# A three-block decoder layer on one core: down projection on float16 parts, context masks on ScalarE, and new instruction orders

## Chip, cores and metric

The kernel runs on one core of a Trainium2 chip (trn2). The metric is device time in microseconds of one launch; three runs of the kernel before give a median of 391.01 us.

## The reference

The layer works on x of shape (32, 64, 256), 2048 tokens, in float32. Three blocks, each with a residual and a layernorm without weights:

```
x = layernorm(x + attn(x))          # 16 heads of 16, rope, ternary weights,
                                    # activations rounded to 255 steps per token
x = layernorm(x + xattn(x, ctx))    # 32 query heads of 8 over 8 key/value heads of ctx (32, 64, 64)
x = layernorm(x + ffn(x))
# ffn:
scores = sigmoid(x @ gate_w.T); top 2 of 8 experts
routed = sum over k of  (silu(s*x @ w1[e].T) * (s*x @ w3[e].T)) @ w2[e].T     # s = top score k
out    = routed + (silu(x @ ws1.T) * (x @ ws3.T)) @ ws2.T
```

Hidden size of each expert is 128. The kernel computes all nine experts (eight and the shared one) for every token and multiplies by a score that is zero for experts not chosen.

## The kernel before, in words

The 32 sequences are worked off as 16 tiles of 128 tokens (two sequences each, one token a partition). All weights are loaded once. Each engine has its instructions written out by hand, with semaphores between the engines: a few dozen calls for the first tiles, then a function `turn(t0, t1, ...)` whose arguments are the tiles at different stages of the layer (t0 the newest), run once for each tile, then the calls of the last tiles. The order of the calls in these lists is all that decides what stands behind what on an engine; there is no planner in the program.

PSUM has eight banks: PA0 and PA1 for self attention, PB0 and PB1 for cross attention, UP0 and UP1 for the up projections, TR for every transpose and the output projection, ACC for the down projection.

- Self attention: quantise (GpSimd), transpose, project q, k, v, rope on VectorE (L552) and GpSimd (L1474), float16 high and low parts of q and k, scores, maxima, exponents, probabilities, output.
- Cross attention: the context is scaled and split, cn and c_hi on ScalarE (L1129, L1132), c_part on GpSimd (L1445). `spread_context` (L625) multiplies c_part by four masks of heads into `cs`, four VectorE instructions of 256 float16 elements for each tile. x1 is split, transposed into stacks (L1729) and copied by ScalarE to xs (L1151). Scores (L1742), maxima (L631), exponents (L1759, L1761), probabilities (L1163), output (L1774).
- Feed-forward: x2 is transposed and split into float16 parts xTh and xTl. The up weights w1, w3, gate are multiplied on the chip by a power of two (so that their largest fits float16's range) and split, w13h on ScalarE (L1036), w13l on VectorE (L531). `up` (L1804) makes an expert pair of 512 columns from six float16 matmuls (the shared expert and the gate have 264 columns). ScalarE takes tanh (L1208), VectorE gates and multiplies (L696, L714) to hh, TensorE transposes hh (L1812) into TR, ScalarE copies the high part hTh (`h_high`, L1219), VectorE takes the low part hTl (`h_low`, L722).
- `down` (L1825): for each expert three matmuls of 256 columns, hTh by w2h, hTl by w2h, hTh by w2l, added up in ACC. All four are float32r here; the w2 parts come from a ScalarE cast (L1040) and a GpSimd difference (L1455). A tile has five steps, the shared expert alone (3 matmuls) and four pairs (6 matmuls each), 27 matmuls in all.
- `residual_c` (L729) adds 2 x ACC to x2, then statistics, a normalisation on ScalarE, and the store.

The scales of the up weights: `largest_w13` (L497) takes maxima of four chunks, TensorE transposes and spreads them (`gather_largest`, `spread_largest`, in bank UP1), `scales_w13` (L510 to L524) rounds the largest to a power of two. `keep_busy` (L1575) puts spare matmuls into the first tiles' gaps on TensorE.

## Time and profile before

| what | us |
|---|---|
| median of three runs | 391.01 |
| lowest and highest run | 388.27, 391.2 |
| the profiled execution, its own time | 390.59 |
| its span, first to last instruction | 388.8 |
| mean granted TensorE clock | 0.987 of full speed |

The span is what the profile's rows share out; some 1.8 us lie around it. TensorE's matmuls overlap: a row's mean is the time from the start of one to its modelled end, so the time that a group of them takes is read from the start of the group to the start of the next. The chain of waits does that: it follows the last instruction back, and each piece's length is the time that it alone accounts for. PE is TensorE, PEld its weight loads, DVE VectorE, ACT ScalarE, POOL GpSimd.

### The profile page before, as it was taken

What the parts mean: (1) busy time and instruction counts of PE and PEld (TensorE: products, weight loads), DVE (VectorE), ACT (ScalarE), POOL (GpSimd) and SP (SyncE); (2) the same over time, 40 slices, a digit from 0 to 9 for tenths busy, and PEclk for the clock granted to TensorE, in tenths of its full rate; (3) what the DMA queues carried; (4) which work ended last, traced back from release to release, by engine and by line L of the source; (5) the groups of instructions that cost most, each with busy time, mean ns of one, the idle gap of its engine ahead of it and who ended that gap; (6) DMA issues with size and microseconds to landing.
All of it is one profiled execution on the core that took longest, in us unless ns stands there. A gap on an engine that the chain in (4) does not pass through costs nothing.

```text
span 388.8 us, 14086 instructions
## 1 busy us (share of the span) xinstructions
PE 363.7 (94%) x5401; PEld 291.3 (75%) x5417; DVE 335.4 (86%) x1016; ACT 292.3 (75%) x702; POOL 166.3 (43%) x347
## 2 busy tenths in 40 slices
PE   8678777999999999999999999999999999999993
PEld 7666565777777878787878788777778787877752
DVE  7999988788888899898989898988898998977673
ACT  3347976779797979787888979797979788775551
POOL 2435075444535354436354544545354445241112
PEclk9999998899999999999999999999999999999998
DMA  8993000000000000000000000000000000000000
GB/s 288 323 391 132 3 2 2 5 2 3 2 16 3 16 3 15 3 16 3 15 3 2 17 2 16 4 16 2 16 3 17 3 15 3 17 3 16 0 16 28
DMA packets 7299, 13.98 MB, mean 36 GB/s; under 512 B 896, under 2 KB 5760, under 8 KB 6720
## 3 DMA queue, kind: packets, MB, share of 16 engines
q1 hardware_dynamic: 7232, 13.08, 9.6%
q8 instruction: 43, 0.70, 0.8%
q14 instruction: 24, 0.20, 0.2%
HBM read 10.98 MB, written 2.10 MB: 34 GB/s over the span
## 4 chain that ended last, share of the span: by engine, by line
PE 79%; DVE 4%; ACT 2%; issue 2%; POOL 1%; POOLq 0%; DVEq 0%; ACTq 0%
PE UP L1804 25%; PE ACC L1825 13%; PE PB L1774 8%; PE TR L1812 4%; PE PB L1742 4%; PE PB L1759 4%; PE PB L1761 4%; PE PA L1701 3%; PE PA L1672 2%; PE PB L1729 2%; PE PA L1690 2%; PE PA L1653 2%; PE PA L1688 1%; PE PA L1660 1%; PE PA L1631 1%
## 5 line engine op out<-in xcount | busy, mean ns | idle before, releaser
L1825 PE MATMUL ACC<-w2h,hTh 128*128 128x256 f32 x144 | 49.1, 341 | 0.2 <-DVE hTl L722 0.2
L1474 POOL TENSOR_TENSOR rope<-rope_c,rope_s 128x256 f32<-128x256 f32 x16 | 11.8, 737 | 86.8 <-DVE rope_s L552 86.8
L1804 PE MATMUL UP<-w13h,xTh 128*128 128x512 f16 (+1 forms) x160 | 45.1, 364 | 0.7 <-DVE hh L707 0.4
L1163 ACT ACTIVATE probsB<-PB,b_scale 128x512 f32<-128x512 f32 x64 | 43.5, 709 | 2.2 <-PE PB L1761 1.8
L1804 PE MATMUL UP<-w13h,xTl 128*128 128x512 f16 (+1 forms) x160 | 45.0, 363 | 0.0
L1804 PE MATMUL UP<-w13l,xTh 128*128 128x512 f16 (+1 forms) x160 | 44.8, 362 | 0.0
L1208 ACT ACTIVATE th<-UP,gate_s 128x128 f32<-128x128 f32 x128 | 39.0, 377 | 6.5 <-PE UP L1804 6.5
L631 DVE TENSOR_REDUCE mB<-PB 128x8 f32<-128x512 f32 x64 | 43.1, 686 | 0.2 <-PE PB L1742 0.2
L1219 ACT CAST hTh<-TR 128x256 fp32r<-128x256 f32 (+1 forms) x80 | 28.8, 360 | 18.6 <-PE TR L1812 17.3
L1825 PE MATMUL ACC<-w2h,hTl 128*128 128x256 f32 x144 | 40.6, 282 | 0.0
L1825 PE MATMUL ACC<-w2l,hTh 128*128 128x256 f32 x144 | 40.6, 282 | 0.0
L696 DVE SCALAR_TENSOR_TENSOR ug<-th,UP 128x256 f32<-128x256 f32 (+1 forms) x80 | 31.0, 387 | 9.7 <-ACT th L1208 8.9
L714 DVE SCALAR_TENSOR_TENSOR hh<-UP,gate_s,ug 128x128 f32<-128x128 f32 x128 | 38.4, 342 | 0.2
L722 DVE TENSOR_TENSOR hTl<-TR,hTh 128x256 fp32r<-128x256 f32 (+1 forms) x80 | 31.3, 391 | 7.6 <-ACT hTh L1219 7.4
L1759 PE MATMUL PB<-mTB,select 128*128 128x128 bf16 x256 | 36.3, 222 | 0.9 <-ACT mTB L1157 0.6
L1761 PE MATMUL PB<-xs,cs 128*128 128x64 f16 x512 | 36.2, 194 | 0.0
L1774 PE MATMUL PB<-vB,probsB 128*64 128x18 f32 x1024 | 34.6, 211 | 0.1
L1761 PEld LDWEIGHTS PB<-xs,cs 128*128 128x128 f16 x512 | 32.1, 99 | 2.1 <-issue 0.3
L1774 PEld LDWEIGHTS PB<-vB,probsB 128*64 128x64 f32 x1024 | 32.4, 138 | 1.1 <-ACT probsB L1163 0.4
L1759 PEld LDWEIGHTS PB<-mTB,select 128*128 128x128 bf16 x256 | 25.2, 98 | 6.6 <-ACT mTB L1157 1.2
L1825 PEld LDWEIGHTS ACC<-w2h,hTh 128*128 128x128 f32 x144 | 27.4, 191 | 3.3 <-DVE hTl L722 0.4
L568 DVE TENSOR_REDUCE mA<-PA 128x8 f32<-128x512 f32 x32 | 20.7, 685 | 10.5 <-PE PA L1672 10.4
(182 smaller groups left out, 1055.3 us busy)
## 6 DMA issues: line engine op xcount, KB each, us to landing
w<-w SPq DMA_DIRECT2D x4, 512.0 KB, 10.9
out<-y SPq DMA_DIRECT2D x16, 128.0 KB, 1.7
x_all<-x SPq DMA_DIRECT2D x1, 1792.0 KB, 9.7
cT<-ctx_t SPq DMA_DIRECT2D x1, 1536.0 KB, 9.9
vB<-ctx_v SPq DMA_DIRECT2D x1, 1152.0 KB, 12.2
w2f<-w SPq DMA_DIRECT2D x1, 1024.0 KB, 12.6
c_all<-ctx SPq DMA_DIRECT2D x1, 512.0 KB, 5.3
cT<-ctx_t SPq DMA_DIRECT2D x1, 512.0 KB, 11.7
```

What stands on the lines that cost most here:

```text
L631: V.tensor_reduce(mB[:, k * 8:k * 8 + 8], heads(PB[k % 2][:], SEQ), axis=AX.X, op=ALU.max).then_inc(mB_done, 1)
L696: V.scalar_tensor_tensor(out=ug[:, k, 0:w], in0=th[:, k, 0:w], scalar=1.0, in1=UP[k][:, 0:w], op0=ALU.add, op1=ALU.mult).then_inc(u_ready, 1)
L714: last = V.scalar_tensor_tensor(out=hh[:, k, e * P:(e + 1) * P], in0=UP[k][:, w + e * P:w + (e + 1) * P], scalar=gate_s[:, 1, ex:ex + 1], ...
L722: V.tensor_tensor(hTl[:, k, 0:w], TR[:, 0:w], hTh[:, k, 0:w].bitcast(F32), ALU.subtract).then_inc(hTl_ready, 1)
L1163: S.activation(probsB[:, 4 * k:4 * k + 4].rearrange("p h t -> p (h t)"), PB[k % 2][:], ACT.Exp, scale=b_scale[:, t:t + 1]).then_inc(probsB ...
L1208: last = S.activation(th[:, k, e * P:(e + 1) * P], UP[k][:, e * P:(e + 1) * P], ACT.Tanh, scale=gate_s[:, 0, ex:ex + 1] if n else w_half[: ...
L1219: S.copy(hTh[:, k, 0:w], TR[:, 0:w]).then_inc(hTh_ready, 1)
L1759: T.matmul(PB[n % 2][:, first:first + P], selB[:, hp * P:(hp + 1) * P], mTB[:], start=True, stop=False)
L1761: last = T.matmul(PB[n % 2][:, first + b * SEQ:first + (b + 1) * SEQ], cs[:, t % 2, c, b, 2 * half:2 * half + 2].rearrange("p h t -> p (h ...
L1774: last = T.matmul(PB[0][b * SEQ:(b + 1) * SEQ, first:first + 2 * (XD + 1)], probsB[:, hp, b * SEQ:(b + 1) * SEQ], vB[:, t, b, hp // 8 * 2 ...
L1804: last = T.matmul(UP[m % 2][:, 0:w_], a[:, t % 2, k], (w13h, w13l)[w][:, k, first:first + w_], start=(n == 0), stop=(n == 5))
L1825: last = T.matmul(ACC[:, 0:HID], a[:, m % 2, e * P:(e + 1) * P], w[:, ex], start=(m == 0 and n == 0), stop=(m == NB - 1 and e == 1 and n = ...
```

## The change

1. The parts of w2 and of h become float16. w2 is multiplied by a power of two of its own, found like that of the up weights: `largest_w2` takes maxima of three chunks (VectorE), both largest are transposed and spread together, `scales_up_down` makes the scales in two columns. `scale_w2` multiplies w2 in place on ScalarE, chunk by chunk, and the cast to w2h waits for it. h's parts take a factor `h_scale` on the way out of PSUM: the copy of the high part becomes an ACTIVATE with a scale per partition, the low part a product and a difference in one instruction. `residual_c` undoes both with `y_scale`.
2. `spread_context` moves from VectorE to ScalarE, four ACTIVATEs with a scale per partition.
3. The lists of calls are written anew on all engines, and w2 is loaded ahead of the rest of the context.

```diff
-        w2h = sb("w2h", [P, NE + 1, HID], F32R)
-        w2l = sb("w2l", [P, NE + 1, HID], F32R)
+        w2h = sb("w2h", [P, NE + 1, HID], F16)
+        w2l = sb("w2l", [P, NE + 1, HID], F16)
...
-        hTh = sb("hTh", [P, 2, 2 * P], F32R)
-        hTl = sb("hTl", [P, 2, 2 * P], F32R)
+        hTh = sb("hTh", [P, 2, 2 * P], F16)
+        hTl = sb("hTl", [P, 2, 2 * P], F16)
...
+            sp.dma_start(w2f[:, 0:NE], w2).then_inc(ld_ffn2, 16)
+            sp.dma_start(w2f[:, NE], ws2).then_inc(ld_ffn2, 16)
             load_context(1, slice(CTX_TILES, ntiles))
             sp.dma_start(vB[:].rearrange("p t b q h d -> p (t b q h d)"), ctx_v).then_inc(ld_ctxv, 16)
-            sp.dma_start(w2f[:, 0:NE], w2).then_inc(ld_ffn2, 16)
-            sp.dma_start(w2f[:, NE], ws2).then_inc(ld_ffn2, 16)
...
+            def largest_w2(n):
+                dve.wait_ge(ld_ffn2, LOADS2)
+                V.tensor_reduce(wmax[:, WCHUNK + n:WCHUNK + n + 1], w2f[:, chunk2[n]].rearrange("p e n -> p (e n)"),
+                                axis=AX.X, op=ALU.max, apply_absolute_value=True).then_inc(wmax_part[1], 1)
...
+                V.tensor_scalar(w_up[:], inverse, RANGE, None, ALU.mult).then_inc(w_scale, 1)
+                V.scalar_tensor_tensor(out=h_scale[:], in0=inverse[:, 0:1], scalar=0.5, in1=inverse[:, 0:1],
+                                       op0=ALU.mult, op1=ALU.mult).then_inc(w_scale, 1)
...
-                V.tensor_tensor(hTl[:, k, 0:w], TR[:, 0:w], hTh[:, k, 0:w].bitcast(F32),
-                                ALU.subtract).then_inc(hTl_ready, 1)
+                V.scalar_tensor_tensor(out=hTl[:, k, 0:w], in0=TR[:, 0:w], scalar=h_scale[:, 0:1], in1=hTh[:, k, 0:w],
+                                       op0=ALU.mult, op1=ALU.subtract).then_inc(hTl_ready, 1)
...
-                V.scalar_tensor_tensor(out=resC[:], in0=ACC[:, 0:HID], scalar=2.0, in1=x2[:, t % 2],
+                V.scalar_tensor_tensor(out=resC[:], in0=ACC[:, 0:HID], scalar=y_scale[:, 0:1], in1=x2[:, t % 2],
                                        op0=ALU.mult, op1=ALU.add).then_inc(resC_ready, 1)
...
+            def scale_w2(n):
+                act.wait_ge(w_scale, 2)
+                S.activation(w2f[:, chunk2[n]], w2f[:, chunk2[n]], ACT.Copy, scale=w_up[:, 1:2]).then_inc(w2_scaled, 1)
...
             def high_part_w2(n):
-                act.wait_ge(ld_ffn2, LOADS2)
+                act.wait_ge(w2_scaled, n + 1)
...
+            def spread_context(t):
+
+                act.wait_ge(c_ready, at(t, c_ready, 1))
+                if t > 1:
+                    act.wait_ge(eB_ps, at(t - 1, eB_ps, 0))
+                for h in range(4):
+                    last = S.activation(cs[:, t % 2, :, :, h], c_part[:].rearrange("p (c b t) -> p c b t", c=2, b=2), ACT.Copy,
+                                        scale=cst[:, C_MASKB + h:C_MASKB + h + 1])
+                last.then_inc(cs_ready, 1)
...
-                S.copy(hTh[:, k, 0:w], TR[:, 0:w]).then_inc(hTh_ready, 1)
+                S.activation(hTh[:, k, 0:w], TR[:, 0:w], ACT.Copy, scale=h_scale[:, 0:1]).then_inc(hTh_ready, 1)
```

How the lists move is shown at three places. The first is ScalarE in a steady turn, from the first normalisation of one tile (into x and x_parts) to the copy of its stacks xs. Before:

```order
L1044 ACTIVATE x<-resA,stA 128x256
L1044 ACTIVATE x_parts<-resA,stA 128x8x32
L1095 COPY qs<-PA 128x1024
L1219 CAST hTh<-TR 128x256
L1151 COPY xs<-PB 128x1024
L1208 ACTIVATE th<-UP,gate_s 128x128 x4
L1219 CAST hTh<-TR 128x256
```

The same place on ScalarE in the changed kernel:

```order
L1012 ACTIVATE x<-resA,stA 128x256
L1012 ACTIVATE x_parts<-resA,stA 128x8x32
L1063 COPY qs<-PA 128x1024
L1108 ACTIVATE cs<-c_part,cst 128x4x64 x4
L1197 ACTIVATE hTh<-TR,h_scale 128x256
L1186 ACTIVATE th<-UP,gate_s 128x128 x2
L1129 COPY xs<-PB 128x1024
L1069 COPY mTA<-PA 128x128
L1186 ACTIVATE th<-UP,gate_s 128x128 x2
```

The four masks (cs) and two of the four tanh instructions stand now between the copy of q (qs) and the copy of the x1 stacks (xs).

The second place is VectorE in the fill, from the first residual to the first scale of the weights (wpow). Before:

```order
L615 SCALAR_TENSOR_TENSOR resA<-TR,ga,x_all 128x256
L497 TENSOR_REDUCE wmax<-w 128x1
L537 BN_STATS stA<-resA 128x6
L492 TENSOR_SCALAR v_scale<-peak,v_c 128x14
L542 BN_AGGR stA<-stA 128x2
L497 TENSOR_REDUCE wmax<-w 128x1
L501 TENSOR_REDUCE wmax<-wmax 128x1
L625 TENSOR_SCALAR cs<-c_part,cst 128x4x64 x4
L505 TENSOR_REDUCE wtop<-UP 1x1
L562 TENSOR_SCALAR ks<-PA,cst 128x16x64 x2
L510 TENSOR_SCALAR wpow<-UP 128x1
```

The same place on VectorE in the changed kernel:

```order
L635 SCALAR_TENSOR_TENSOR resA<-TR,ga,x_all 128x256
L509 TENSOR_REDUCE wmax<-w2f 128x1
L557 BN_STATS stA<-resA 128x6
L509 TENSOR_REDUCE wmax<-w2f 128x1
L513 TENSOR_REDUCE wlarge<-wmax 128x1
L562 BN_AGGR stA<-stA 128x2
L501 TENSOR_REDUCE wmax<-w 128x1
L505 TENSOR_REDUCE wlarge<-wmax 128x1
L582 TENSOR_SCALAR ks<-PA,cst 128x16x64 x2
L517 TENSOR_REDUCE wtop<-UP 2x1
L519 TENSOR_SCALAR wdiag<-cst,wtop 2x2
L588 TENSOR_REDUCE mA<-PA 128x8
```

The reductions over w2 (wmax from w2f; a third one stands earlier), the diagonal (wdiag) and a reduction of tile 1's scores (mA) are ahead of the scales now, and the masks of tile 0 (cs) are gone.

The third place is ScalarE in the fill, the last rows ahead of the first xTh, on which the first up projection waits. Before:

```order
L1040 CAST w2h<-w2f 128x768
L1151 COPY xs<-PB 128x1024
L1036 ACTIVATE w13h<-w,w_up 128x1156
L1101 COPY mTA<-PA 128x128
L1044 ACTIVATE x<-resB,stB 128x256
L1111 ACTIVATE probsA<-PA,a_scale 128x512
L1171 CAST xTh<-TR 128x256
```

The same place on ScalarE in the changed kernel:

```order
L1108 ACTIVATE cs<-c_part,cst 128x4x64 x4
L1129 COPY xs<-PB 128x1024
L1004 ACTIVATE w2f<-w2f,w_up 128x768
L1069 COPY mTA<-PA 128x128
L1004 ACTIVATE w2f<-w2f,w_up 128x768
L1012 ACTIVATE x<-resB,stB 128x256
L1079 ACTIVATE probsA<-PA,a_scale 128x512 x2
L1008 CAST w2h<-w2f 128x768 x2
L1149 CAST xTh<-TR 128x256
```

The scaling of w2 (w2f), two casts of it and the masks of tile 1 stand ahead of xTh; the last high part of w13 has moved to an earlier place.

## Rows read from the trace of the kernel before

**Rows 1.** The page: busy us, share of the span and instructions.

```profile
PE 363.7 (94%) x5401; PEld 291.3 (75%) x5417; DVE 335.4 (86%) x1016; ACT 292.3 (75%) x702; POOL 166.3 (43%) x347
```

**Rows 2.** Windows: length, busy PE, PEld, DVE, ACT, POOL, clock, DMA share, GB/s.

```profile
0.00:36.37 36.37, 27.32 (x286) 24.50 (x290) 32.83 (x79) 15.45 (x34) 13.80 (x27) 1.00 0.87 303
36.37:64.53 28.16, 20.91 (x395) 16.86 (x391) 25.86 (x59) 23.15 (x39) 13.53 (x18) 1.00 0.01 2
64.53:82.07 17.54, 16.89 (x235) 11.69 (x237) 13.42 (x42) 12.38 (x30) 9.31 (x14) 0.81 0.01 3
209.21:229.94 20.73, 20.68 (x329) 16.67 (x330) 18.63 (x60) 17.49 (x43) 9.84 (x22) 1.00 0.03 9
```

**Rows 3.** The chain of waits in one turn (start, us, piece).

```profile
209.21 0.80 PE ACC L1825 x6
...
213.02 0.71 PE ACC L1825 x6
...
214.38 0.22 PE PA L1642 x2
...
214.66 1.29 PE UP L1804 x6
...
227.20 0.36 PE ACC L1825 x3
...
228.50 0.77 PE ACC L1825 x6
...
229.94 0.80 PE ACC L1825 x6
```

**Rows 4.** ScalarE's longest wait in that turn: us in total, times, longest.

```profile
ACT hTh L1219 <- PE TR L1812: 1.0, 2, 0.9
```

**Rows 5.** Groups by line and form: count, busy us, mean ns, idle before.

```profile
L1132 ACT ACTIVATE c_hi<-cT,low_inv 128x256 f16<-128x256 f32 x16 | 8.0, 500 | 0.0
L625 DVE TENSOR_SCALAR cs<-c_part,cst 128x256 f16<-128x256 f16 x64 | 14.5, 291 | 0.0
L696 DVE SCALAR_TENSOR_TENSOR ug<-th,UP 128x256 f32<-128x256 f32 x64 | 26.5, 414 | 9.7 <-ACT th L1208 8.9
L722 DVE TENSOR_TENSOR hTl<-TR,hTh 128x256 fp32r<-128x256 f32 x64 | 26.7, 417 | 7.6 <-ACT hTh L1219 7.4
L1825 PEld LDWEIGHTS ACC<-w2h,hTl 128*128 128x128 f32 x144 | 27.4, 190 | 0.5
L1804 PEld LDWEIGHTS UP<-w13h,xTl 128*128 128x128 f16 x160 | 15.8, 99 | 15.9 <-issue 0.6
```

**Rows 6.** Timeline of ScalarE in a turn: start, us, instruction.

```profile
211.31 0.50 ACT L1129 ACTIVATE cn<-cT,peak_inv 128x256 f32<-128x256 f32 x1
211.71 0.50 ACT L1132 ACTIVATE c_hi<-cT,low_inv 128x256 f16<-128x256 f32 x1
...
212.65 0.60 ACT L1044 ACTIVATE y<-resC,stC 128x256 f32<-128x256 f32 x1
...
213.99 0.37 ACT L1219 CAST hTh<-TR 128x256 fp32r<-128x256 f32 x1
214.25 0.51 ACT L1048 ACTIVATE rnd<-att,ga 128x256 f32<-128x256 f32 x1
```

**Rows 7.** Timelines of VectorE and ScalarE in the fill.

```profile
31.14 1.35 DVE L497 TENSOR_REDUCE wmax<-w 128x1 f32<-128x1156 f32 x1
48.04 1.85 DVE L625 TENSOR_SCALAR cs<-c_part,cst 128x256 f16<-128x256 f16 x4
49.93 1.41 DVE L531 SCALAR_TENSOR_TENSOR w13l<-w,w_up,w13h 128x1156 f16<-128x1156 f32 x1
60.73 3.05 DVE L531 SCALAR_TENSOR_TENSOR w13l<-w,w_up,w13h 128x1156 f16<-128x1156 f32 x1
...
51.27 0.85 ACT L1040 CAST w2h<-w2f 128x768 fp32r<-128x768 f32 x1
```

**Rows 8.** The chain in the drain: one of the last casts of h.

```profile
378.57 0.38 ACT hTh L1219
```

More of the change, by code:

```diff
@@ L503, in largest_of_all, with scales_up_down @@
             def largest_of_all():
                 dve.wait_ge(wtop_ps, 1)
-                V.tensor_reduce(wtop[:], UP[1][0:1, 0:P], axis=AX.X, op=ALU.max).then_inc(wtop_ready, 1)
-            def scales_w13():
+                V.tensor_reduce(wtop[:], UP[1][0:2, 0:P], axis=AX.X, op=ALU.max).then_inc(wtop_ready, 1)
+                dve.wait_ge(wtop_ready, 1)
+                V.tensor_scalar(wdiag[:], ident[0:2, 0:2], wtop[:, 0:1], None, ALU.mult).then_inc(wtop_ready, 1)
+            def scales_up_down():
+                large, wide, rest, power, inverse = (wpow[:, k] for k in range(5))
@@ L923, in turn @@
                     mask_k(t0)
+                if t2 is not None:
+                    denominators_b(t2)
                 if t3 is not None:
@@ L962, in _ @@
+                if t2 is not None:
+                    x_low(t2)
+                if t1 is not None:
+                    low_maxima_b(t1)
+            run(turn, 2, 5, 5, 19)
             h_low(13, 4)
             gate_top(14)
+            gate_ties(14)
             gated(14, 0)
+            gate_keys(14)
             times_up(14, 0)
-            gate_ties(14)
-            gate_keys(14)
             gate_key_top(14)
             gate_select(14)
-            residual_c(13)
-            gated(14, 1)
@@ L1298, in _ @@
             exp_b(1, 3)
+            tanh_up(0, 2)
+            high_part_w2(2)
             norm_a(2)
             norm_a_high(2)
-            def turn(t0, t1, t2, t3, t4, t5):
+            copy_stacks_a(3)
+            spread_context(2)
+            h_high(0, 1)
+            tanh_up(0, 3)
+            copy_stacks_b(2)
+            h_high(0, 2)
+            copy_maxima_a(3)
+            tanh_up(0, 4)
+            exp_a(3, 0)
+            exp_a(3, 1)
+            norm_b(1)
+            h_high(0, 3)
@@ L1376, in _ @@
-            h_high(13, 3)
+            run(turn, 2, 7, 7, 20)
             x_high(14)
+            copy_maxima_b(15)
+            h_high(13, 4)
             gate_tanh(14)
+            gate_scores(14)
+            norm_c(12)
             tanh_up(14, 0)
-            h_high(13, 4)
-            norm_c(12)
-            gate_scores(14)
-            copy_maxima_b(15)
             exp_b(15, 0)
+            exp_b(15, 1)
             tanh_up(14, 1)
+            exp_b(15, 2)
+            tanh_up(14, 2)
+            exp_b(15, 3)
```

611 lines of the change are left out of this document (281 added, 330 removed).

## The prediction, made before the changed kernel had run

> **What bounds the kernel now.** I read the page's busy shares first: TensorE is busy for 94% of the span, VectorE for 86%, ScalarE for 75% [rows 1]. Such an average hides stages, so the chain of waits and the windows come next. By the chain the program has three stages: a fill of 82.07 us until the first down step of tile 0, 267.44 us from there to the same step of tile 13 (the step that stands at 227.20 in tile 7's turn [rows 3]), and 39.29 us of drain. In the middle the work repeats every 20.73 us: one down step starts at 209.21 and again at 229.94 [rows 3]. That makes twelve such turns and a shorter one of 18.68 us. In a turn TensorE is busy for 20.68 us, VectorE for 18.63, ScalarE for 17.49 [rows 2], and the chain inside it is made of TensorE's own instructions, one behind the other [rows 3]. ScalarE waits there for TensorE, longest for a transposed h, 0.9 us [rows 4]. So in the middle a microsecond taken from TensorE is a microsecond of the turn, as long as ScalarE, idle for 20.73 - 17.49 = 3.24 us of it, can take what the change gives it. In the fill VectorE is the densest, busy for 32.83 of the first 36.37 us and 25.86 of the next 28.16; ScalarE has 23.15 in the latter [rows 2].
>
> **TensorE: the down projection.** A tile has 27 matmuls of 256 columns there, in five steps. On the chain these take 0.80, 0.71, 0.77 twice, and 0.36 us for the one of three matmuls, 3.41 together (one 0.77 stands for both in [rows 3]). The float16 price stands in the same turn: six matmuls of 512 float16 columns take 1.29 us, 0.215 each, so 0.108 for 256, and the two 256-column matmuls of the v projection take 0.22 us [rows 3]. 27 x 0.108 = 2.90, a gain of 0.51 to 0.52 us a turn. Some of it is the steady pace (0.71 / 6 = 0.119 against 0.108), the rest the start of a step behind short matmuls: a float32r weight load takes 190 ns, a float16 one 99 [rows 5], and has less to hide behind there. Bounds: 0.2 us if only the starts improve, 0.7 if the seams around the steps shrink too. I take 0.52.
>
> **ScalarE: what it is given.** First, four masks a tile, each 256 float16 elements from SBUF times a scale read per partition. The nearest row is c_hi, the same engine, size and output type: 500 ns each [rows 5], and 0.40 us from start to start when back to back (211.31 to 211.71) [rows 6]. Four are 4 x 0.40 + 0.10 = 1.7 us. Second, the high part of h turns from a cast of 0.37 us into an ACTIVATE with a scale per partition, nearest again c_hi with 0.50: 0.13 for each of the four wide ones and some 0.07 for the narrow one, 0.6 us a tile; back to back it is 0.26 (213.99 to 214.25) against 0.40, so the difference is real [rows 6]. ScalarE then needs 17.49 + 1.7 + 0.6 = 19.8 us of a turn of 20.2. Low bound: masks at the 0.26 spacing of a cast and no dearer h, 18.6; high bound: masks and h at the 0.60 of the normalisations [rows 6], 17.49 + 2.4 + 1.2 = 21.1. I take 19.8, since c_hi is the same instruction but for its pattern. Idle time falls from 3.24 to 0.4 us, so nearly every wait has to be filled by the order. The new turn does put the masks and a tanh where ScalarE idled for 0.9 us, between the copy of q and that of the x1 stacks ([rows 4] and the first order above). The masks wait for GpSimd's c_part, which now follows the statistics of the first normalisation; ScalarE has two normalisations of 0.6 and the copy of q ahead of them, so the wait is covered; behind it are queued h's high part, a tanh and the x1 stacks, and TensorE's scores wait for those. I book 0.05 us a turn for waits that surface.
> The trace prices a mask at 291 ns on VectorE and its nearest kin at 500 on ScalarE [rows 5]. The Trainium skill (ScalarE: Activation LUTs, Rules for kernel authors) says to give a multiply to VectorE rather than ScalarE. By that rule the move is a loss of 0.2 us a mask wherever ScalarE is the bound; it would make the turn 21.1 in the dear case, the second rival below.
>
> **VectorE.** It loses the masks, 0.84 us a turn (their mean is in [rows 5]). The low part of h becomes one instruction with a product and a difference; such an instruction on 256 elements from PSUM takes 414 ns, the old one 417 [rows 5], so nothing. The residual's constant becomes a scale per partition: nothing. VectorE falls to 17.8 of 20.2 us; even at 0.1 more for each low part it is no bound.
>
> **Middle.** -0.52 + 0.05 = -0.47 a turn, 12 x 0.47 and 0.4 for the short one: -6.0 us. Bounds: -8.5 (13 x 0.65) and +5.3 (13 x 0.41, if 21.1 sets the turn).
>
> **The fill.** VectorE gets three reductions of 768 elements; that of 1156 takes 1.35 us [rows 7], so about 0.9 each, 2.7, and some four tiny ones of 0.15: +3.3 us. It loses the masks of tiles 0 and 1, 14.5 / 16 = 0.9 us [rows 5] and 1.85 [rows 7]: -2.7. But the reductions stand ahead of the scales and the masks of tile 1 stood behind them, so the scales come about 2.4 us later, and with them the high parts of w13. ScalarE gets three more passes over w2 at 0.85 [rows 7], 2.5 us, and the masks of tiles 0 to 2, 5.1 us, where it had 28.16 - 23.15 = 5.0 us idle until 64.53. So the first up step, at 64.53 before, should start 3 to 5 us later. Against this, more of tiles 1 to 3 is then done ahead of it, and the stretch behind it has room: ScalarE was busy for 12.38 of 17.54 us there, and the granted clock was 0.81, a part of it at the lower level of 1.2 GHz, after TensorE had been busy for only 20.91 of 28.16 us [rows 2]. I take +1.5 us for the fill; bounds -1 and +5.
> The last low part of w13 took 3.05 us beside GpSimd's low parts of w2, the others 1.41 [rows 7]. The Trainium skill (SBUF — State Buffer, on the port pair that VectorE and GpSimd share) says that whichever of the two holds the pair makes the other wait for its whole instruction. By it the later place of w2's low parts gives back up to 1.6 us here; that is inside the lower bound of the fill.
>
> **Transfers.** w2 is asked for ahead of the rest of the context and its v. The queues carry data at 0.87 of their time until 36.37 us and nothing after [rows 2]; v is first read by tile 0's cross attention, behind masks, scores and exponents that all come after that. Nothing.
>
> **The drain.** 81 down matmuls at 0.011 less are -0.9 us where all are on the chain. Three casts of h stand on it, 0.38 us each, of which one is shown [rows 8]; with a fourth they grow by 0.13: +0.5. Net -0.4; bounds -2 and +1.
>
> **Sum.** The profiled execution took 390.59 us, 388.8 of it span and 1.8 around it, 0.1% under the median of the runs, 391.01. 390.6 + 1.5 - 6.0 - 0.4 = 385.7 us.
>
> **The rivals.**
> 1. Waits give the gain back: with 0.4 us of idle, one wait a turn for a transposed h or x2 surfaces on ScalarE and holds TensorE for the bank that it empties. For: such waits are there now, up to 0.9 us [rows 4]. Against: the longest stood where the new order has filled. With 0.4 us a turn exposed the middle gives 13 x 0.12 = 1.6: 390.6 + 1.5 - 1.6 - 0.4 = 390.1.
> 2. ScalarE becomes the bound, and the kernel slower. Place: masks and h in each turn; price 21.1 us a turn. It decides from 2.7 us added (20.2 - 17.49); over 3.2 the turn is longer than before. 390.6 + 1.5 + 5.3 = 397.4, or 394.7 at half of it. For: 98% busy by my own sum. Against: it needs 0.60 a mask, and the same instruction shows 0.40 [rows 6].
> 3. The fill takes the gain: scales late, ScalarE dense from 42 us on. With +5 there, 389.2.
> 4. float16 doesn't do what it says: pace 0.119, starts as slow. 390.6 + 1.5 + 0.6 = 392.7. Against: the v projection's 0.11 for 256 columns [rows 3].
>
> **How the numbers follow.** Forecast 0.66 (its own range 381 to 388.5), rival 1 0.16, rival 2 0.07, rival 3 0.08, rival 4 0.03. A measurement of this kernel tells about 1% from no change, here 387.1 and 394.9. Faster by over 1%: the forecast less the 0.04 of it that ends over 387.1, 0.62. Within 1%: that 0.04, rivals 1 and 3, and most of 4, 0.30. Slower: rival 2 and the rest, 0.08. The range, 381.0 to 391.0, holds the forecast and rivals 1 and 3; outside stay rivals 2 and 4 and a low end in which both lower bounds meet.
>
> **What would show it.** Right: 20.2 to 20.3 us between equal down steps, five steps of about 0.65 (0.32 the short one) with weight loads of 99 ns, masks at 0.40 from start to start, ScalarE busy for 19.5 to 20 us of a turn, tile 0's first down step at 82 to 85 us. Wrong: a turn over 20.5 with ScalarE back to back or TensorE waiting for h's high part, or a first down step after 86 us.

## The result: slower by 1.5%

| what | before | after |
|---|---|---|
| median, us | 390.54 (four runs beside it) | 395.93 (395.43 to 396.32, four runs) |
| ratio to the kernel before | | 1.0148, 95% interval 1.0103 to 1.0193 |
| span of the profiled execution, us | 388.8 | 394.5 |

The forecast was 385.7 us, with a range up to 391.0. The first rows are the page of the changed kernel, as [rows 1] were of the one before, and its chain's shares by engine.

```profile
PE 366.5 (93%) x5435; PEld 276.4 (70%) x5435; DVE 335.6 (85%) x960; ACT 319.3 (81%) x769; POOL 163.2 (41%) x347
...
PE 54%; DVE 14%; ACT 10%; issue 6%; POOL 2%; ACTq 0%; POOLq 0%; DVEq 0%
```

The same shares in the kernel before:

```profile
PE 79%; DVE 4%; ACT 2%; issue 2%; POOL 1%; POOLq 0%; DVEq 0%; ACTq 0%
```

TensorE's weight loads fell by 15 us, which is float16 at work. Yet DVE and ACT, 24% together where it was 6%, now stand in the chain that sets the end, a chain that in the middle of the kernel before held TensorE alone [rows 3].

To see where the time lies I take the shared expert's down step (three matmuls) of each tile as a mark, by the start of its first matmul in the timeline. (The prediction took the same step from the chain, where tile 0's starts at 82.07; by this mark it is 81.72.) For the kernel that came out best, "folded, rope first" in the experiments below, the split is given too.

| stretch, us | before | after | folded, rope first |
|---|---|---|---|
| fill, to tile 0's mark | 81.72 | 84.25 | 84.40 |
| twelve turns, to tile 12's | 248.80 | 250.62 | 245.46 |
| the short one, to tile 13's | 18.64 | 19.42 | 19.32 |
| drain, to the end of the span | 39.64 | 40.21 | 39.12 |
| span | 388.8 | 394.5 | 388.3 |

All four stretches of the changed kernel grew: 2.5, 1.8, 0.8 and 0.6 us. The mark of tile 0 is that of a single execution, and the granted clock moves it (see "The fill"): from 60 to 80 us that was 0.83 before, 0.91 in the two others. A steady turn takes 20.85 us in place of 20.73. The window of one turn of the changed kernel, columns as in [rows 2]:

```profile
190.97:211.81 20.84, 20.70 (x330) 15.60 (x329) 18.62 (x56) 18.92 (x48) 9.61 (x22) 1.00 0.03 8
```

ScalarE, the engine that the prediction put at 98%, idles for 1.9 us of it. TensorE reads as busy for all but 0.14 us, but a matmul's record that waits for its operands still counts, so only the chain tells. It shows (start, us, piece):

```profile
193.50 0.66 PE ACC L1818 x6
194.15 0.32 PE TR L1780 x2
...
194.76 0.36 ACT vA L1056
...
195.90 0.20 ACT vA L1056
...
196.29 0.27 ACT mTB L1135
...
196.58 0.48 ACT hTh L1197
197.06 0.02 issue
197.09 0.03 DVE hTl L732
197.12 0.37 issue
197.49 0.46 DVE rope_c L572
197.94 0.20 issue
198.15 0.74 DVE rope_s L572
...
199.12 0.59 DVE rt L680
...
199.84 0.56 DVE rt L685
200.40 0.27 DVE hh L717
200.67 0.05 issue
200.72 1.47 PE UP L1797 x6
```

This is a loop. TensorE transposes x2 at 194.15. ScalarE copies it, then copies v (four times, from 194.76), the maxima mTB, and only then takes the high part of h of the last pair. VectorE has by then been idle for 0.95 us, takes the low part, two rope products, the choice of the experts (rt) and hh. Only then may TensorE start the second pair's up step, for which bank UP0 must be read out. From 194.47 to 200.72 the chain is off TensorE, 6.25 us; the rest of the turn, 14.6 us, from 200.72 past the turn's end to the same transposes one turn later, is TensorE's. 14.6 + 6.25 = 20.85. What TensorE does between 194.47 and 200.72 is beside the chain, so a gain there is worth nothing. The waits of the turn (us in total, times, longest) show the place where VectorE stands, and so does its timeline:

```profile
DVE hTl L732 <- ACT hTh L1197: 1.3, 2, 0.9
...
197.09 0.48 DVE L732 SCALAR_TENSOR_TENSOR hTl<-TR,h_scale,hTh 128x256 f16<-128x256 f32 x1 [0.95 <-ACT hTh L1197]
```

What the edits did by form, to be read beside [rows 5] (L1197 against the 0.37 us cast of [rows 6], L732 against the 417 ns of L722):

```profile
L732 DVE SCALAR_TENSOR_TENSOR hTl<-TR,h_scale,hTh 128x256 f16<-128x256 f32 x64 | 30.7, 480 | 17.4 <-ACT hTh L1197 17.1
L1197 ACT ACTIVATE hTh<-TR,h_scale 128x256 f16<-128x256 f32 x64 | 30.6, 478 | 7.6 <-PE TR L1805 5.9 <-PE ACC L1818 0.5
L1108 ACT ACTIVATE cs<-c_part,cst 128x256 f16<-128x256 f16 x64 | 27.6, 526 | 0.0
L1818 PEld LDWEIGHTS ACC<-w2h,hTl 128*128 128x128 f16 x144 | 14.1, 98 | 1.2
L680 DVE SCALAR_TENSOR_TENSOR rt<-rt,cst 128x8 f32<-128x8 f32 x16 | 8.1, 504 | 0.6
L685 DVE SCALAR_TENSOR_TENSOR rt<-rt 128x8 f32<-128x8 f32 x16 | 7.6, 476 | 0.0
```

VectorE's idle time ahead of the wide hTl has grown to 17.4 us in all, where [rows 5] had 7.6. The last two rows were not expected: two instructions of eight elements that took 226 and 246 ns in the kernel before. In the drain the last passes of h stand alone on the chain, one pass being transposes, high part, low part, and the next transposes into the same bank TR. ScalarE's high parts there (timeline) show the length of a pass:

```profile
383.87 0.47 ACT L1197 ACTIVATE hTh<-TR,h_scale 128x256 f16<-128x256 f32 x1
385.45 0.47 ACT L1197 ACTIVATE hTh<-TR,h_scale 128x256 f16<-128x256 f32 x1 [1.11 <-PE TR L1805]
```

1.58 us from one to the next. In the kernel before it was 1.42; the first of its rows is also in [rows 8]:

```profile
378.57 0.37 ACT L1219 CAST hTh<-TR 128x256 fp32r<-128x256 f32 x1
379.99 0.37 ACT L1219 CAST hTh<-TR 128x256 fp32r<-128x256 f32 x1 [1.05 <-PE TR L1812]
```

So two suspects came out of the trace: the loop, and the dearer passes of h over the one bank. Behind both the tests keep a third in view, ScalarE's greater load.

### The profile page after: what moved, and what is told of

The parts are those of the page before. It is cut to its first block, busy times and chain, and to the rows that moved or that the text cites. A ratio compares the mean times of both kernels' runs of the same rounds, so it can differ in the third digit from the quotient of the medians.

```text
span 394.5 us, 14148 instructions
## 1 busy us (share of the span) xinstructions
PE 366.5 (93%) x5435; PEld 276.4 (70%) x5435; DVE 335.6 (85%) x960; ACT 319.3 (81%) x769; POOL 163.2 (41%) x347
## 4 chain that ended last, share of the span: by engine, by line
PE 54%; DVE 14%; ACT 10%; issue 6%; POOL 2%; ACTq 0%; POOLq 0%; DVEq 0%
PE UP L1797 17%; PE PB L1767 7%; PE ACC L1818 6%; ACT vA L1056 4%; PE PB L1735 3%; PE TR L1805 3%; PE PA L1694 3%; DVE rope_s L572 2%; ACT hTh L1197 2%; DVE rt L680 2%; PE PA L1665 2%; DVE rt L685 2%; PE PA L1681 2%; PE PA L1646 2%; PE PA L1653 1%
## 5 line engine op out<-in xcount | busy, mean ns | idle before, releaser
L732 DVE SCALAR_TENSOR_TENSOR hTl<-TR,h_scale,hTh 128x256 f16<-128x256 f32 (+1 forms) x80 | 36.3, 454 | 22.0 <-ACT hTh L1197 21.6
L1197 ACT ACTIVATE hTh<-TR,h_scale 128x256 f16<-128x256 f32 (+1 forms) x80 | 36.8, 460 | 9.0 <-PE TR L1805 5.9
L641 DVE TENSOR_REDUCE mB<-PB 128x8 f32<-128x512 f32 x64 | 42.2, 682 | 0.6 <-PE PB L1735 0.5
L1186 ACT ACTIVATE th<-UP,gate_s 128x128 f32<-128x128 f32 x128 | 40.3, 374 | 2.7 <-PE UP L1797 2.4
L1818 PE MATMUL ACC<-w2h,hTh 128*128 128x256 f16 x144 | 39.3, 273 | 0.4 <-DVE hTl L732 0.4
L1818 PE MATMUL ACC<-w2l,hTh 128*128 128x256 f16 x144 | 39.2, 273 | 0.0
L1818 PE MATMUL ACC<-w2h,hTl 128*128 128x256 f16 x144 | 39.2, 273 | 0.0
L724 DVE SCALAR_TENSOR_TENSOR hh<-UP,gate_s,ug 128x128 f32<-128x128 f32 x128 | 37.4, 334 | 0.1
L1805 PE MATMUL TR<-cst,hh 128*128 128x128 f32 x144 | 29.1, 275 | 1.5 <-DVE hTl L732 1.1
L1805 PEld LDWEIGHTS TR<-cst,hh 128*128 128x128 f32 x144 | 18.1, 140 | 14.5 <-issue 8.2
```

The source lines that it names most:

```text
L641: V.tensor_reduce(mB[:, k * 8:k * 8 + 8], heads(PB[k % 2][:], SEQ), axis=AX.X, op=ALU.max).then_inc(mB_done, 1)
L724: last = V.scalar_tensor_tensor(out=hh[:, k, e * P:(e + 1) * P], in0=UP[k][:, w + e * P:w + (e + 1) * P], scalar=gate_s[:, 1, ex:ex + 1], ...
L732: V.scalar_tensor_tensor(out=hTl[:, k, 0:w], in0=TR[:, 0:w], scalar=h_scale[:, 0:1], in1=hTh[:, k, 0:w], op0=ALU.mult, op1=ALU.subtract).t ...
L1186: last = S.activation(th[:, k, e * P:(e + 1) * P], UP[k][:, e * P:(e + 1) * P], ACT.Tanh, scale=gate_s[:, 0, ex:ex + 1] if n else w_half[: ...
L1197: S.activation(hTh[:, k, 0:w], TR[:, 0:w], ACT.Copy, scale=h_scale[:, 0:1]).then_inc(hTh_ready, 1)
L1805: last = T.transpose(TR[:, e * P:(e + 1) * P], hh[:, m % 2, e * P:(e + 1) * P], ident)
```

## The experiments

Eighteen kernels, each timed beside runs of the kernel before (medians of which lay between 388.8 and 389.9). "Turn" is the steady distance between first up steps of neighbouring tiles in the profiled execution, "mark" tile 0's shared down step. Marks bear comparison less well than turns, as "The fill" shows.

| kernel | us | ratio [95%] | turn | mark |
|---|---|---|---|---|
| rope first (changed kernel) | 392.37 | 1.0066 [1.0035, 1.0096] | 20.54 | 84.02 |
| rope sums wait | 401.8 | 1.0317 [1.0288, 1.0347] | 21.37 | 85.30 |
| masks back | 438.28 | 1.1247 [1.1224, 1.127] | 23.3 | 90.88 |
| old orders, float16 | 395.0 | 1.0139 [1.0092, 1.0186] | 20.78 | 84.06 |
| old orders, float16, masks on ScalarE | 403.01 | 1.0349 [1.0289, 1.0409] | 20.78 | 90.36 |
| float32r (changed kernel) | 399.48 | 1.0249 [1.0204, 1.0294] | 21.06 | 82.80 |
| old orders, float32r, scales kept | 396.84 | 1.0202 [1.0127, 1.0277] | 20.88 | 85.46 |
| old orders, float16, folded | 391.4 | 1.003 [0.9991, 1.0068] | 20.51 | 85.39 |
| folded (changed kernel) | 391.91 | 1.0077 [1.0047, 1.0108] | 20.57 | 84.28 |
| folded, rope first | 389.77 | 1.0027 [0.9997, 1.0056] | 20.44 | 84.40 |
| the same, h and maxima ahead of v | 404.07 | 1.0396 [1.0363, 1.0429] | 21.56 | 85.00 |
| changed kernel, h and maxima ahead of v | 405.48 | 1.0428 [1.0402, 1.0454] | 21.65 | 83.03 |
| fill: w13 laid out anew | 391.87 | 1.0051 [1.0025, 1.0077] | 20.44 | 86.16 |
| fill: and a cast of w2 later | 391.04 | 1.0052 [1.0022, 1.0082] | 20.44 | 84.29 |
| kernel before, w13 laid out anew | 391.92 | 1.0081 [1.0051, 1.011] | 20.73 | 82.47 |
| fill: work of w2 later | 393.0 | 1.0082 [1.0055, 1.0109] | 20.44 | 84.89 |
| fill: tile 1's masks on VectorE | 390.64 | 1.0034 [1.0005, 1.0063] | 20.44 | 84.12 |
| fill: both | 393.83 | 1.0086 [1.0055, 1.0116] | 20.44 | 86.07 |

### The loop

Rope first: on VectorE one rope product goes ahead of h's last low part, into the idle 0.95 us.

```diff
+                if t0 is not None:
+                    rope_part(t0, 0)
                 if t4 is not None:
                     h_low(t4, 4)
                 if t0 is not None:
-                    rope_part(t0, 0)
                     rope_part(t0, 1)
```

> The changed kernel with one swap in VectorE's turn: the first rope product stands ahead of the low part of the last expert pair, where VectorE idled 0.95 us for ScalarE. Theory 1 (a loop: x2's transposes, xTh, four v copies, h's last high part, its low part, rope, gate, first hh, up step 2, and round): 0.74 us of the loop's VectorE work goes into the idle time, the turn falls from 20.85 to 20.2 to 20.35 us, bounded by TensorE again, and the kernel to 387 to 390 us. Theory 2 (ScalarE carries too much): the turn stays at 20.8 to 20.9 us, 395 to 396 us. Theory 3 (the lock between VectorE and GpSimd at the gate alone): no change in the turn, as the rope adds only move along with the gate.

20.54 us a turn, 0.31 less, and 3.6 us in all by the medians of two batches (3.2 by the ratios). The chain of a turn now holds TensorE alone but for one copy and one low part of x2. So the loop was real; but the turn stopped at 20.54, not at 20.2 to 20.35, and the time at 392.4, above the 387 to 390 that theory 1 had.

Rope sums wait: GpSimd's two rope additions, which ran beside the choice of the experts, wait until it is done.

```diff
+                if t4 is not None:
+                    pool.wait_ge(route, at(t4, route, 3))
                 if t1 is not None:
                     add_rope(t1)
```

> The changed kernel with GpSimd's rope additions held back until the two gate instructions on VectorE are over (594 and 560 ns beside them, 227 and 246 in the kernel before). Theory 3 (that collision is what was lost): both gate rows back to 0.23 and 0.25 us, turn 20.2 to 20.3, 387 to 389 us. Theory 1: the loop gets 0.68 us shorter as well, so the same 20.2 to 20.3, unless the later rope sum puts q and k on the loop in its place. Theory 2: turn stays at 20.85 us, 395 to 396.

The choice of experts became as cheap as before:

```profile
L680 DVE SCALAR_TENSOR_TENSOR rt<-rt,cst 128x8 f32<-128x8 f32 x16 | 3.6, 227 | 0.6
L685 DVE SCALAR_TENSOR_TENSOR rt<-rt 128x8 f32<-128x8 f32 x16 | 3.5, 221 | 0.0
```

but the turn rose by 0.5 us, which none of the three theories had in its bounds; only theory 1 named the way that it could fail. The chain of this kernel shows what took its place: the later sum, behind it the high parts of q and k on ScalarE, and behind these a tanh and cross attention's probabilities, for which TensorE waits.

```profile
203.44 0.72 POOL rope L1467
204.17 0.69 POOL rope L1468
...
206.48 0.41 ACT qk_parts L1040
206.90 0.41 ACT cn L1097
207.30 0.52 ACT th L1186 x2
207.82 0.59 ACT probsB L1141
208.40 0.04 issue
208.45 1.11 PE PB L1769 x32
```

GpSimd's additions do slow these two instructions (see the last section), but this is no way round it.

The same loop was tried from ScalarE's side, on the changed kernel and on the folded one with the rope product first: h's last high part and the maxima's copy ahead of the four copies of v.

```diff
-                if t1 is not None:
-                    v_heads(t1)
+                if t5 is not None:
+                    h_high(t5, 4)
                 if t3 is not None:
                     copy_maxima_b(t3)
-                if t5 is not None:
-                    h_high(t5, 4)
+                if t1 is not None:
+                    v_heads(t1)
                 if t4 is not None:
                     gate_tanh(t4)
```

> The changed kernel with that one move on ScalarE alone (h's last high part and the maxima's copy ahead of the copies of v). Theory A (the loop runs through this high part, 0.98 us after its transposes): 0.3 to 0.6 us a turn less, 20.3 to 20.55, 389 to 392. Theory B (the copies of v then delay gate's tanh, from which the same VectorE rows hang): 20.85 or more, 396.

> As the one before, and on ScalarE h's last high part and the maxima's copy ahead of the four copies of v (1.5 us). Theory A (that high part, late by 0.6 us behind v, still holds TensorE's transposes or VectorE): another 0.1 to 0.2 us a turn, 20.1 to 20.25, 387 to 388.5. Theory B (no longer on the path): no change from the one before. Theory C (v's copies, now later, hold gate's tanh and the choice of experts): slower by 0.2 us a turn or more.

Both made the turn longer, by 0.8 and 1.1 us. ScalarE's timeline in the first of the two shows why: it now idles for 1.15 us until h is transposed, and the copies of v, behind it, hold the gate's tanh back.

```profile
198.82 0.47 ACT L1197 ACTIVATE hTh<-TR,h_scale 128x256 f16<-128x256 f32 x1 [1.15 <-PE TR L1805]
199.19 0.26 ACT L1135 COPY mTB<-PB 128x128 bf16<-128x128 bf16 x1
199.34 1.51 ACT L1056 ACTIVATE vA<-PA,v_scale 64x128 f32<-64x128 f32 x4
200.87 0.27 ACT L1168 ACTIVATE tanh_g<-UP,w_half 128x8 f32<-128x8 f32 x1
```

That is theory C in one and B in the other, with a loss far above the one that they named. Of the two places where the loop was tried, only VectorE's opened it.

### The parts one by one

The orders of before with float16 alone, masks on VectorE:

> The order of the kernel before with the float16 down projection alone: w2's maxima, scales and scaling added, masks on VectorE as before. Theories 1 and 3 (the new order made the loop, float16 itself is worth 0.52 us a turn): turn 20.2 to 20.3 us, middle -6 us, fill +2 to +5, so 386 to 389 us. Theory 2 in the form that the dearer high part of h alone overloads ScalarE: turn 20.6 or more, 392 to 396 us.

The down steps shrank as forecast, 0.66 us for six matmuls, 2.97 a turn in place of 3.41. The turn did not: 20.78. The new orders were thus not the cause of the whole loss; float16 with its scales brings nothing in the old ones either. These are the numbers of theory 2, but not its cause: from 200 to 300 us ScalarE was busy for 85.7 us, where it was 83.8 before. The chain of this kernel stays on TensorE, but its pieces at the bank TR grew: the two transposes of x2 take 0.41 us where they took 0.22.

Then the masks go to ScalarE too, ahead of the copy of the x1 stacks.

> The orders of before, with parts 1 and 2 of the change (float16 parts, masks on ScalarE, put in ahead of the copy of the x1 stacks). The same orders with float16 alone took 395.0 us and a turn of 20.78. Theory A (neither part gives time in these orders, ScalarE has room for the masks): 394 to 396, turn 20.7 to 20.9, ScalarE at 20.0 of it. Theory B (masks on ScalarE lengthen the way to h's high part): 397 to 400, turn 21.0 to 21.2. Theory C (VectorE, relieved by 0.84 us a turn, was the hidden limit): under 392, turn 20.5.

The turn is the same, 20.78, as theory A had it, though ScalarE is now busy for 93.6 of the 100 us from 200 to 300 in place of 85.7: the clearest sign here against its load as the cause. But the total isn't the same: 403.0. The loss lies at the ends. Tile 0's mark comes 6.3 us later, and 0.9 more lies between the first up steps of tiles 13 and 14. In steady turns of these orders the masks on ScalarE cost nothing; in the fill they do, where they are put in front of the x1 stacks without regard for what else is due. How much of the 6.3 us is the masks' own is not shown, as the granted clock from 60 to 80 us was 0.74 here and 1.00 without them. Masks back on VectorE within the new orders was to be the counterpart:

```diff
                 if t3 is not None:
                     times_up(t3, 1)
+                if t1 is not None:
+                    spread_context(t1)
```

> The changed kernel with the four context masks back on VectorE (behind the first up product of the turn), all else in the new order. Theory 2 (ScalarE's load): ScalarE's 18.9 us a turn fall to 17.2, the turn to 20.2 to 20.4, 387 to 390 us. Theory 1: the masks don't stand inside the slow part of the loop, so the turn stays at 20.8 to 21.0 and the time at 394 to 398; VectorE's 0.84 us may add to it.

At 23.3 us a turn (a few of 24.9) it says nothing about ScalarE. VectorE stood still for 28.6 us in all for GpSimd's c_part, which comes late there, a bad place for the masks:

```profile
L645 DVE TENSOR_SCALAR cs<-c_part,cst 128x256 f16<-128x256 f16 x64 | 20.8, 387 | 28.6 <-POOL c_part L1437 28.6
```

So this kernel can't be set against the changed one. That ScalarE's load was the cause remains unsupported.

What float16 is worth in the new orders: the changed kernel with float32r parts.

> The changed kernel with float32r parts of w2 and h again, scaling and new orders kept. Theory A (the loop through ScalarE and VectorE sets the turn; 21 of 27 down matmuls lie in its TensorE part of 14.6 us): these 21 cost 0.4 us a turn more, so 21.2 us and 400 to 402 in all. Theory B (TensorE has waits to spare and float16 is worth nothing in these orders): 396, turn 20.85.

21.06, and 399.5, a little under theory A's bounds: float16 gives 0.21 us a turn and 3.5 in all (medians of two batches), so the down steps earned half of the 0.44 us by which they shrank. And the dearer passes of h by themselves, with float32r parts in the old orders:

> The orders of before and float32r parts, with only the scales kept: w2 scaled in place, h's high part an ACTIVATE with a scale, its low part a product and a difference. So the down steps cost what they did before, and only the passes of h over the bank TR are dearer, by 0.17 us each. Theory A (the passes stand in the way of TensorE and their price adds to the down steps): turn 21.1 to 21.2, 399 to 401. Theory B (they bind only once TensorE has become faster, a maximum and no sum): turn 20.73 to 20.85, 392.5 to 395 with the dearer fill of 2.3 us.

20.88, 0.15 more than the kernel before with down steps as they were: the passes cost time on their own, though less than the sum of theory A (21.1). The turn is barely over the upper end of theory B and the total, 396.8, is 1.8 over its own: the mark came 3.7 us later than before, not 2.3. Against the same orders with float16 parts the turn is 0.10 longer, so with dear passes that is all that float16 is worth in the old orders.

### The passes of h

If the passes are the cause, they can be made cheap again. h_scale is a power of two, so it may as well be multiplied into the factors of hh, two small numbers a token, before h exists. The high part is then a cast and the low part a difference.

```diff
-                V.tensor_tensor(w_square[:], w_half[:], w_half[:], ALU.mult)
+                dve.wait_ge(w_scale, 2)
+                V.scalar_tensor_tensor(out=w_square[:], in0=w_half[:], scalar=h_scale[:, 0:1], in1=w_half[:],
+                                       op0=ALU.mult, op1=ALU.mult)
...
-                V.scalar_tensor_tensor(out=hTl[:, k, 0:w], in0=TR[:, 0:w], scalar=h_scale[:, 0:1], in1=hTh[:, k, 0:w],
-                                       op0=ALU.mult, op1=ALU.subtract).then_inc(hTl_ready, 1)
+                V.tensor_tensor(hTl[:, k, 0:w], TR[:, 0:w], hTh[:, k, 0:w], ALU.subtract).then_inc(hTl_ready, 1)
...
-                S.activation(hTh[:, k, 0:w], TR[:, 0:w], ACT.Copy, scale=h_scale[:, 0:1]).then_inc(hTh_ready, 1)
+                S.copy(hTh[:, k, 0:w], TR[:, 0:w]).then_inc(hTh_ready, 1)
...
-                G.tensor_tensor(gate_s[:, 1], gate_s[:, 0], gate_s[:, 0], ALU.mult).then_inc(sh_ready, 1)
+                G.tensor_scalar(gate_s[:, 1], gate_s[:, 0], h_scale[:, 0:1], None, ALU.mult).then_inc(sh_half, 1)
+                pool.wait_ge(sh_half, at(t, sh_half, 1))
+                G.tensor_tensor(gate_s[:, 1], gate_s[:, 1], gate_s[:, 0], ALU.mult).then_inc(sh_ready, 1)
```

> The orders of before with float16 parts, but h_scale multiplied into the factors of hh beforehand (into w_square on VectorE and into the squared scores on GpSimd), so that h's high part is a plain cast again (0.37 us) and its low part a plain difference. Theory A (the dearer passes of h over the bank TR, 1.59 in place of 1.42 us, ate the gain of float16): turn 20.3 to 20.5, 388.5 to 391. Theory B (something else holds TensorE at 20.7): turn 20.7 to 20.8, 394 to 395, as the same orders with float16 took 395.0.

> The changed kernel with h_scale multiplied into the factors of hh beforehand, so h's high part is a plain cast and its low part a plain difference. Theory A (a loop of 14.6 us on TensorE and 6.25 us on ScalarE and VectorE sets the turn of 20.85; one high and one low part lie in it): 0.15 us a turn less, 20.7, and the drain 0.5 shorter: 393 to 394. Theory B (all five passes of h count here too, as in the orders of before): 0.27 less or more, under 20.6, 391 to 392.

> Both: the first rope product ahead of h's last low part on VectorE (20.54 us a turn and 392.4 in all by itself), and h_scale folded into the factors of hh. Theory A (once the loop is open, TensorE with its seams on TR sets the turn, and each dearer pass counted): 20.25 to 20.4, 388.5 to 390. Theory B (20.54 is what TensorE itself needs in these orders): 20.5, 392.

20.51 in the old orders (from 20.78), 20.57 in the new ones (from 20.85). Each gains 0.27 or 0.28 a turn: theory A in the old orders (0.4 us above its upper end in the total), theory B in the new. With the rope product first it is 20.44, between its two theories, and the total, 389.8, is in theory A's. The rows of that last kernel show what became cheap:

```profile
L735 DVE TENSOR_TENSOR hTl<-TR,hTh 128x256 f16<-128x256 f32 x64 | 26.9, 420 | 5.4 <-ACT hTh L1200 4.4
L1200 ACT CAST hTh<-TR 128x256 f16<-128x256 f32 x64 | 24.5, 382 | 7.4 <-PE TR L1810 6.1 <-PE ACC L1823 0.5
```

and a turn's window shows TensorE without a gap; the chain of that turn, too, is TensorE's alone:

```profile
207.21:227.65 20.44, 20.44 (x331) 15.75 (x329) 18.43 (x56) 18.38 (x48) 9.98 (x22) 1.00 0.03 9
```

The two cures overlap: 0.28 and 0.31 alone, 0.41 together. Once the loop is open, the passes count for less. In the new orders the gain of folding is more than the one high and one low part that the loop holds (0.16 us). The rest lies at the high part's start: behind the start of the maxima's copy mTB the scaled copy came 0.29 us later (196.29 and 196.58 above), the plain cast 0.16. In that kernel the way off TensorE is 6.0 us in place of 6.25, and the chain passes it by.

Cheap passes still let through only a part of what the down steps won: the old orders went from 20.73 to 20.51, so 0.22 of 0.44 us. In their chain the transposes right behind two of the shorter down steps take 0.41 and 0.31 us where they took 0.22 before. That fits a pass over TR of the old length with a shorter step beside it; no run tests it by itself.

The best kernel ends about level with the one before, ratio 1.0027 [0.9997, 1.0056]. The table of stretches shows its balance: 3.3 us won in twelve turns and 0.5 in the drain, 2.7 lost in the fill and 0.7 in the short turn.

### The fill

First guess: VectorE's low parts of w13 hold the first up step. The columns are laid out so that shared expert, gate and pairs 1 and 2 come first; the first up steps then need two of four low parts, and the two others move behind tile 1's maxima and behind the first xTl.

```diff
-                        pe.wait_ge(w13_lo, WCHUNK)
+                        pe.wait_ge(w13_lo, 2)
...
+                if m == 3 and t == 0:
+                    pe.wait_ge(w13_lo, WCHUNK)
```

> The folded kernel with the rope product first (389.8 us, turns of 20.44), with the columns of w13 laid out anew: shared expert, gate and pairs 1 and 2 first, so that the first up projections wait for two low parts only; the third low part moves behind tile 1's maxima, the fourth behind the first xTl. Theory A (VectorE's low parts hold the fill): first gate step 1.5 to 3 us earlier than 71.1, 386.5 to 388.5. Theory B (the fill hangs on tile 2's self attention, not on the low parts): first gate step at 70.5 or later, 389.5.

> As the one before, with the second cast of w2 on ScalarE moved from ahead of the first xTh to behind tile 1's maxima copy (0.8 us). Theory A (xTh stands on the path): 0.3 to 0.8 us less than the one before. Theory B (the path goes through tile 2's attention): the same within 0.3 us.

> The kernel before, with the same new layout of w13's columns, its third low part just ahead of the first xTl, the fourth behind it. Theory A (low parts held before's fill too, by 0.5 to 1.5 us): 387.5 to 389. Theory B (its fill hangs on x2 of tile 0): 389 to 390, as it is.

None gained on the kernel that it started from (ratios 1.0051 and 1.0052 against 1.0027, 1.0081 against 1); the mark came at 86.16, 84.29 and 82.47. So the low parts alone don't hold the fill. The second guess was ScalarE, which the windows of 50 to 70 us show at 18.63 in the changed kernel:

```profile
50.00:70.00 20.00, 16.57 (x291) 12.95 (x292) 17.70 (x33) 18.63 (x37) 10.52 (x15) 0.98 0.01 2
```

In one kernel two scalings, a cast and a low part of w2 go behind the first tanh; in one tile 1's masks go back to VectorE; in one both.

> The folded kernel with the rope product first (389.8 us, first gate step 71.1, first down step 84.4), with two of the three scalings of w2 (0.94 us each) and the second cast (0.8) moved on ScalarE from ahead of the first xTh to behind tile 0's first tanh, and the second low part on GpSimd behind them. Theory A (ScalarE, busy for 18.6 of the 20 us from 50 to 70, sets the first gate step): 1 to 2.5 us earlier, 387.5 to 388.8. Theory B (it is given back by the first down steps, which then wait for w2l, or the path is tile 2's attention): 389.5 to 391.

> The same starting point with tile 1's four masks alone back on VectorE, behind the statistics of its first residual: ScalarE loses 1.7 us in the fill, VectorE gains 1.2 to 1.85. Theory A (ScalarE sets the fill): 0.7 to 1.7 us less, 388.0 to 389.0. Theory B (VectorE, 17.7 of 20 us there, sets it): 390 or more.

> Both edits. Theory A (ScalarE sets the fill): the gains add as far as ScalarE's density reaches, 386.5 to 388. Theory B: 389.5 or more.

ScalarE fell to 16.6 to 16.7 us of that stretch with either edit, to 14.7 with both. With the work of w2 moved, the first up step came 1.7 us earlier than 71.1 and the way to the first down step took it back, the mark at 84.89, as theory B had it; the time got worse than that theory's, 1.0082 against 1.0027. With the masks moved the mark gained 0.3 us, and the time did not fall. So neither engine's load alone sets the fill.

The float32r version of the changed kernel, with the same reductions, scalings and orders, had its mark at 82.80, 1.45 us before the changed kernel's. Most of this is the granted clock of the one execution that was profiled. The changed kernel, then the float32r version (the clock is the third number from the end):

```profile
70.00:74.00 4.00, 4.00 (x37) 2.94 (x36) 1.85 (x7) 2.92 (x10) 3.01 (x4) 0.69 0.02 4
```

```profile
70.00:74.00 4.00, 3.37 (x41) 2.23 (x39) 2.85 (x11) 3.94 (x11) 2.97 (x3) 1.00 0.00 0
```

A part of the first stretch lies at the lower level, 1.2 GHz. The first up step's matmuls of 264 columns followed each other there by 0.22 us, at the higher level by 0.11. The two executions stood 0.35 us apart at x2's transposes (68.21 and 67.86), ahead of this, and 1.93 at the second up step (72.79 and 70.86), behind it. From 60 to 80 us the clock was 0.91 in the changed kernel, rope first, the two folded kernels in the new orders and the first layout of w13; it was 1.00 in the layout with the cast moved, in all three kernels of the second guess and in the old orders with float16, plain or folded. Marks that differ by a microsecond or two across these groups prove nothing, and a part of the 1.7 us above may be the clock's. The whole time goes with it too: runs of the kernel before at a mean granted clock of 0.975 took 391.6 to 392.9 us, those at 0.985 or more 387.9 to 390.6. The medians and their ratios, taken over several runs of each kernel, carry the verdicts; what sets the fill is left open.

## Why the prediction was wrong, step by step

- **TensorE, down projection: -0.52 us a turn.** Measured, 3.41 became 2.97, -0.44, and weight loads of 98 ns. The mechanism was right and the size nearly. What was wrong was to take it whole from the turn: in the changed kernel float16 is worth 0.21, in the old orders with cheap passes 0.22, and the turn grew.
- **ScalarE: 19.8 us a turn.** Measured 18.92. The masks' 1.7 us was right (1.74 for four); the total came out lower, and why stays open. "Idle time falls to 0.4, so nearly every wait has to be filled" fell with it: ScalarE kept 1.9 us of idle and still stood on the path.
- **VectorE: "an old one 417, so nothing" for the low part.** This is the sum's first wrong term. The low part went from 417 to 480 ns. The row that I compared with, ug, adds a constant; this one reads its factor per partition. The residual's "nothing" was wrong in the same way, 424 to 470 ns, once a tile.
- **"I book 0.05 us a turn for waits that surface."** This is the step that failed. I priced the dearer high part (0.13 a piece forecast, 0.10 measured) as ScalarE's load alone. But high and low part lie one behind the other in a pass over the single bank TR, with TensorE's next transposes at its end, five times a turn. The pass grew from 1.42 to 1.58 us. Folding the factor away gave 0.27 or 0.28 a turn in both orders.
- **The new orders.** I checked them for ScalarE's load, and not for the way around: x2's transposes, v, the last high part, low part, rope, choice of experts, hh, up step. Moving one rope product gave 0.31. Of the 20.85 - 20.44 = 0.41 us that both cures give, the sum held only the 0.05 for waits. The forecast turn was 20.73 - 0.47 = 20.26, so 0.18 us stay behind even in the best kernel.
- **The fill: +1.5.** Measured +2.5, with the first down step within the 82 to 85 us that were named. The three reductions took 936 ns each, three scalings 939, near their prices. But the first high part of w13 began at 44.28 us in place of 39.89, 4.4 later and not 2.4, and the first up step at 70.87 in place of 64.49, 6.4 later and not 3 to 5. The other side, "the stretch behind it has room", was larger than thought as well: 3.9 us came back before the mark, a part of it by the granted clock, 0.91 from 60 to 80 us in place of 0.83. The last low part of w13, with GpSimd's low parts of w2 now behind it, took 1.42 us in place of 3.05, as the prediction had it.
- **Middle -6.0, drain -0.4.** Measured +2.6 and +0.6. The drain's passes grew by 0.16 each, where I had a cast's 0.13.
- **The rivals.** What came was rival 1, waits that give the gain back, down to its sign for being wrong, "TensorE waiting for h's high part". Its price was bounded by the gain (390.1), as if waits could at most return what was saved. A longer loop has no such bound. Rival 2 (ScalarE full) had the right side and the wrong mechanism, and its 397.4 left out the drain's -0.4; rival 4 (float16 no faster) is refuted by the steps, rival 3 is a part of the truth: the fill is what keeps the best kernel from being faster.

## What to carry to other kernels

When a transfer step between engines shares one buffer (here transposes, high part, low part through one PSUM bank), price an edit to it as a latency of the whole pass, not as load on its engine. That price times the count in a turn is an upper bound: five passes at 0.16 us would be 0.8, and folding gave back 0.27. A factor that is a power of two belongs in the smallest operand upstream, not in the copy out of PSUM. And before a gain on the busiest engine is booked, walk the chain once round a turn in the new order: what stands in a loop with it can lengthen the turn by more than was won, though no engine is full. Last, read the granted clock of a stretch before comparing the stretch between two profiled executions.

## What the runs showed of the hardware

**A factor read per partition costs time on either engine.** From PSUM, 128x256: ScalarE 478 ns with it and 382 for the cast to the same type; VectorE 480 with it and 420 for the difference to the same type. In both pairs the instruction is another one too. In the cleanest pair, the residual (L739), it is the same; this went from a constant to such a factor and from 424 ns to 470 ns (the group of the kernel before, then that of the changed one):

```profile
L729 DVE SCALAR_TENSOR_TENSOR resC<-ACC,x 128x256 f32<-128x256 f32 x16 | 6.8, 424 | 4.3 <-PE ACC L1825 4.3
```

```profile
L739 DVE SCALAR_TENSOR_TENSOR resC<-ACC,y_scale,x 128x256 f32<-128x256 f32 x16 | 7.5, 470 | 0.9 <-PE ACC L1818 0.9
```

The Trainium skill (ScalarE: Activation LUTs, What ACT_TABLE_LOAD costs) puts some 93 ns on each per-partition operand of an ACTIVATE and says that back-to-back ones overlap by as much. The rows agree: 96 ns more for the scaled copy than for the cast, and four masks of 526 ns in 1.74 us, so 0.40 from start to start and some 0.12 of overlap, a little more than it says.

**VectorE and GpSimd in each other's way.** In the changed kernel two instructions of eight elements, both inputs in SBUF, took 504 and 476 ns beside GpSimd's rope additions, and 227 and 221 when these waited: 0.53 us a turn in VectorE's part of the loop. In the timeline of the changed kernel the longer of them ends as the addition does:

```profile
198.97 0.72 POOL L1467 TENSOR_TENSOR rope<-rope_c,rope_s 128x256 f32<-128x256 f32 x1 [6.57 <-DVE rope_s L572]
...
199.12 0.59 DVE L680 SCALAR_TENSOR_TENSOR rt<-rt,cst 128x8 f32<-128x8 f32 x1
...
199.65 0.72 POOL L1468 TENSOR_TENSOR rope<-rope_c,rope_s 128x256 f32<-128x256 f32 x1
...
199.84 0.56 DVE L685 SCALAR_TENSOR_TENSOR rt<-rt 128x8 f32<-128x8 f32 x1
```

199.12 + 0.59 = 199.71, and the addition ends at 199.69; the second pair ends at 200.40 and 200.37. The Trainium skill (SBUF — State Buffer, Who interferes with whom) describes an exclusive lock on a port pair that both share, held for a whole instruction; the rows fit that.
